# Row maxima of the first attention unit moved into the projection stage, and one ring of six PSUM banks for attention's scores

## The edit

The buffers of attention's scores (q, k, v, row maxima, causal mask, bounds) are allocated around both stages, in a new class `Scores`. In the projection stage, the first two units are loaded during sequences 1 to 3, and the first unit's 32 entries, with the turn of the first half of its maxima, are computed during the last sequence: TensorE puts one behind the second `kt` of an output and the others of its list behind the output, into banks 0 and 1, and VectorE reduces them between its subtractions. `FIRST_ROUND` and the loads ahead of it leave the attention stage. There, entries and transposed scores take their banks from one ring of six, in the order of the letters of `STEPS`, which are reordered; a bank is waited for by whoever used it last, the row maximum (`s_used`) or the exponential (`p_ready`). The FFN weights' maxima are taken in 12 overlapping pieces of 690 columns instead of 4 of 2,048; the first pieces wait until the projection weights are split, and the staging ring of these has 3 slots instead of 4. The reduction over partitions for the bound goes by a TensorE transpose and VectorE instead of GpSimd.

```diff
-def phase_qkv0(nc, psum, x_t, wq, wk, wv, q_dram, k_dram, v_dram, ffn_w, w_max):
+@dataclass
+class Scores:
...
+    def load_qk(self, eng, q_dram, k_dram, u, s, c, r, of_q, loaded):
+        dst = self.qst[s][:, c, :, :] if of_q else self.kst[s][:, :, c * CH:(c + 1) * CH]
+        src, part = (q_dram, (0, 0, 1)[r]) if of_q else (k_dram, (0, 1, 0)[r])
+        view = src[u, part].rearrange("(h d) t -> d h t", d=HD)[:, :, c * CH:(c + 1) * CH]
+        eng.dma_start(f32(dst[r * HD:(r + 1) * HD, :, :]), view).then_inc(loaded, 16)
+    def load_v(self, eng, v_dram, u, s, loaded):
+        eng.dma_start(self.vs[s][:, :, :], v_dram[u].rearrange("(t p) e -> p t e", p=P)).then_inc(loaded, 16)
...
+    def load_max(self, eng, s, c, loaded):
+        for part in range(2):
+            src = self.max_rows[part * HPG * CT:(part + 1) * HPG * CT, c, :]
+            row = 3 * HD + part
+            dst = f32(self.qst[s][row:row + 1, c, :, :]).rearrange("o g (t q) -> o (g t) q", q=P)
+            eng.dma_start(dst, src).then_inc(loaded, 16)
...
+    def reduce_rows(self, dve, bank, junk, c, tile, g):
+        n = P * (CT * c + tile + 1)
+        flat = len(bank.shape) == 2
+        view = lambda ap: ap if flat else ap.rearrange("p (a n) -> p a n", a=2)
+        col = g * CT + tile
+        return dve.tensor_tensor_reduce(view(junk[:, 0:n]), bank, view(self.causal[:, SEQ - n:SEQ]), 1.0, FLOOR,
+                                        ALU.add, ALU.max, self.rowmax[:, c, col:col + 1])
...
+    def negate_hi(self, dve, c):
+        return dve.tensor_scalar(self.negmax[:, c, 0, :], self.rowmax[:, c, :], -1.0, None, ALU.mult)
...
+    def turn(self, pe, bank, c, ident):
+        return pe.transpose(bank, f32(self.negmax[:, c, :, :]).rearrange("p a n -> p (a n)"), ident[:, :])
...
+def phase_qkv0(nc, psum, ident, x_t, wq, wk, wv, q_dram, k_dram, v_dram, ffn_w, first):
...
+    PIECES, LENGTH = 12, 690
+    STEP = (KT * HID - LENGTH) // (PIECES - 1)
...
-        stage = sb("p1_stage", [P, 4, KT * D // 2], F32)
...
-        raw = sb("p1_raw", [P, 2, KT * D], F32)
-        piece_max = sb("p1_piece_max", [P, 2, BATCH], F32)
+        piece_max = sb("p1_piece_max", [P, 2, PIECES], F32)
...
+        stage = sb("p1_stage", [P, 3, KT * D // 2], F32)
+        junk = first.junk[:, :, :].rearrange("p a n -> p (a n)").bitcast(F32)
+        raw = [ap[:, 0:LENGTH] for ap in (junk, first.vs[1][:, :, :].rearrange("p t e -> p (t e)"))]
...
+        ENTRIES = [(0, t, g) for t in range(CT) for g in range(HPG)] + [(1, t, g) for t in range(CT) for g in range(HPG)]
+        TURN = PER_UNIT + 5
+        ENTRIES.insert(TURN, (0, None, None))
+        QK_PLACES = [[]] + [[2 * o, 2 * o + 1] for o in range(2 * GROUPS - 1)]
+        V_PLACES = [[14, 15, 16], [17, 18], [19, 20, 21], [22, 23, 24]]
+        LAST_PLACES = [[25 + o] for o in range(2 * GROUPS)] + [[]] * CT
+        PLACES = [QK_PLACES + V_PLACES, LAST_PLACES]
...
+        def bank_of(k):
+            c, tile, _ = ENTRIES[k]
+            if tile is None:
+                return psum[0:2 * PER_UNIT, 0, 0:P]
+            n = P * (CT * c + tile + 1)
+            return psum[:, k % 2, 0:n] if c == 0 else psum[:, 0:2, 0:n // 2]
...
+                def load_pieces(b, c, k):
+                    for n in range(2):
+                        pool.wait_ge(piece_done, 8 * b + 4 * c + 2 * k + n + 1)
                         pool.sem_inc(passed, 1)
-                        n = raw_v[c].shape[2]
-                        pool.dma_start(raw[:, c, :].rearrange("p (k n) -> p k n", k=n), raw_v[c][b]).then_inc(raw_loaded[c], 16)
+                        pool.dma_start(raw[n], raw_v[n][bass.ds(P * STEP * (4 * b + 2 * c + k), P * LENGTH)].rearrange("(p m) -> p m", p=P)).then_inc(raw_loaded[n], 16)
+                def body(b, last):
+                    for c in range(2):
+                        if not last:
+                            load_pieces(b, c, 0)
                         if not (c and last):
                             pool.wait_ge(xt_lo, 8 * b + 4 * c + 4)
                             pool.sem_inc(passed, 1)
                             load_x(b + c, 1 - c)
+                        if not last:
+                            load_pieces(b, c, 1)
+                pool.wait_ge(w_done, n_w)
...
-                with sp.Fori(0, BATCH) as b:
+                def load_first(u, i):
+                    if i < QK_LOADS:
+                        first.load_qk(sp, q_dram, k_dram, u, u, i // 6, i % 3, i // 3 % 2 == 0, first_qk[u])
+                def stores(b, u, last=False):
+                    i = 0
                     for c in range(2):
                         for j in range(2 * GROUPS):
                             dst = (q_dram, k_dram)[j % 2]
                             dst_v = dst[bass.ds(4 * b + j // 2, 1), :, :, c * CH:(c + 1) * CH].rearrange("o s p t -> p (o s) t")
                             sp.wait_ge(qk_lo, 8 + 16 * b + 8 * c + j + 1)
                             sp.dma_start(dst_v, f32(qk_out[:, j % 4, :, :])).then_inc(qk_stored[j % 4], 16)
+                            if u is not None:
+                                load_first(u, i)
...
+                            sp.wait_ge(s_used, 2 + TURN + 1)
+                            first.load_max(sp, 0, 0, max_loaded)
+                def all_stored(b):
+                    for k in range(4):
...
+                all_stored(0)
+                stores(1, 0)
+                first.load_v(sp, v_dram, 0, 0, first_v)
+                stores(2, 1)
+                sp.wait_ge(piece_done, 2 + 2 * PIECES)
+                first.load_v(sp, v_dram, 1, 1, first_v)
+                stores(3, None, True)
+                all_stored(3)
+                for u in range(2):
+                    sp.wait_ge(first_qk[u], 16 * QK_LOADS)
+                sp.wait_ge(first_v, 16 * 2)
+                sp.wait_ge(max_loaded, 16 * 2)
             @block.tensor
             def _(pe):
...
+                def scores(k):
+                    c, tile, g = ENTRIES[k]
+                    if k == 0:
+                        pe.wait_ge(bound_step, 1)
+                        for n in range(2):
+                            mm = pe.transpose(psum[:, 0, n * P:(n + 1) * P], w_max_cols[:, n, :], ident[:, :])
+                        mm.then_inc(w_max_turned, 1)
+                        pe.wait_ge(first_qk[0], 16 * QK_LOADS)
+                        pe.wait_ge(const_done, CONSTS)
+                        pe.wait_ge(bound_step, 2)
+                    pe.wait_ge(s_used, k + 1 if k < PER_UNIT else k + 2)
+                    if tile is None:
+                        pe.wait_ge(nm_ready, 1)
+                        first.turn(pe, bank_of(k), c, ident).then_inc(s_ready, 1)
+                        return
+                    n = P * (CT * c + tile + 1)
+                    keys = n if c == 0 else n // 2
+                    for k0 in range(0, n, keys):
+                        bank = psum[:, k % 2 if c == 0 else k0 // keys, 0:keys]
+                        mm = pe.matmul(bank, first.qst[0][0:3 * HD, c, g, tile * P:(tile + 1) * P],
+                                       first.kst[0][0:3 * HD, g, k0:k0 + keys], start=True, stop=True)
...
                                     n += 1
+                                if last and kt == 1:
+                                    for k in PLACES[c][o][:1]:
+                                        scores(k)
                             mm.then_inc(proj, 1)
+                            if last:
+                                for k in PLACES[c][o][1:]:
+                                    scores(k)
...
+                def maximum(k):
+                    c, tile, g = ENTRIES[k]
+                    if k == 0:
+                        bounds()
+                    dve.wait_ge(s_ready, k + 1)
+                    if tile is None:
+                        dve.tensor_copy(first.max_rows[:, c, :], bank_of(k)).then_inc(s_used, 1)
...
+                    if c == 1:
+                        dve.wait_ge(s_used, k + 1)
+                    elif k >= 4 and k % 2 == 0:
...
+                        first.negate_lo(dve, c).then_inc(nm_ready, 1)
+                def pieces(b, c, k):
+                    for n in range(2):
+                        dve.wait_ge(raw_loaded[n], 64 * b + 32 * c + 16 * k + 16)
...
+                        dve.wait_ge(piece_done, 2 + 2 * PIECES)
+                        dve.tensor_reduce(w_max[:, :], piece_max[:, :, :], AX.X, ALU.max).then_inc(piece_done, 1)
+                        dve.wait_ge(piece_done, 2 + 2 * PIECES + 1)
+                        dve.tensor_copy(w_max_cols[:, :, :], w_max[:, :, None].to_broadcast([P, 2, P])).then_inc(bound_step, 1)
                     for c in range(2):
                         for j in range(2 * GROUPS):
+                            if last:
+                                for k in PLACES[c][j]:
+                                    maximum(k)
                             dve.wait_ge(qk_hi, 16 * b + 8 * c + j + 1)
```

(166 more changed lines are left out.)

186 lines of the change are left out of this document (115 added, 71 removed).

## The computation

```python
q = (x @ wq).reshape(B, S, H, hd).transpose(0, 2, 1, 3)     # x: 4 x 1024 x 512, f32
k = (x @ wk).reshape(B, S, H, hd).transpose(0, 2, 1, 3)
v = (x @ wv).reshape(B, S, H, hd).transpose(0, 2, 1, 3)
scores = jnp.einsum('bhqd,bhkd->bhqk', q, k) / jnp.sqrt(jnp.asarray(hd, x.dtype))
causal = jnp.tril(jnp.ones((S, S), dtype=bool))
scores = jnp.where(causal, scores, jnp.finfo(x.dtype).min)
attn = jax.nn.softmax(scores, axis=-1)
ctx = jnp.einsum('bhqk,bhkd->bhqd', attn, v)
...
# the FFN behind it: both weights are ternarized against a bound of their largest absolute value
delta = threshold * jnp.max(absW)
mask = absW > delta
```

## The kernel as it stood

| | |
|---|---|
| time, median of 3 | 2612.9 us (2611.81 to 2612.92) |
| profiled execution | 2613.73 us, span 2612.0 us, mean granted TensorE clock 0.965 |
| TensorE matmul busy | 2417.3 us, 93% |
| VectorE busy | 1224.1 us, 47% |
| ScalarE busy | 818.9 us, 31% |
| GpSimd busy | 902.0 us, 35% |
| DMA read and written in HBM | 161.50 MB and 92.27 MB |

### One profiled run, no edit

The page is one execution under the profiler, slowest core; times in us unless marked ns, Lnnn a source line. Parts: engine busy times, 40 slices in busy tenths (PEclk is TensorE's granted clock), DMA queues, the critical chain, the costliest instruction groups (busy, mean ns, idle before and its releaser), DMA issues. The chain is left out here.

```text
span 2612.0 us, 39827 instructions
## 1 busy us (share of the span) xinstructions
PE 2417.3 (93%) x12833; PEld 1800.0 (69%) x12833; DVE 1224.1 (47%) x2498; ACT 818.9 (31%) x1371; POOL 902.0 (35%) x1092
## 2 busy tenths in 40 slices
PE   7999699999999968689999996899999979999997
PEld 5888455555555526578888885688888858888886
DVE  3333477787777749811121113767766371111121
ACT  3222055555555541034444442111101112222221
POOL 0000155565665535323333333516243222222221
PEclk9999699999999988889999998899999989999999
DMA  6665735445445325410102102221312150000010
GB/s 244 225 225 193 190 80 141 109 111 140 112 109 138 85 71 187 171 46 30 64 16 80 53 28 85 97 97 65 119 41 97 48 182 33 32 32 32 32 33 32
DMA packets 154490, 255.29 MB, mean 98 GB/s; under 512 B 9649, under 2 KB 47537, under 8 KB 153905
## 3 DMA queue, kind: packets, MB, share of 16 engines
q1 hardware_dynamic: 137712, 208.20, 26.3%
q0 software_dynamic: 6144, 25.17, 2.9%
q10 hardware_dynamic: 10560, 20.97, 2.3%
HBM read 161.50 MB, written 92.27 MB: 97 GB/s over the span
## 5 line engine op out<-in xcount | busy, mean ns | idle before, releaser
L738 DVE CUSTOM_DVE_ANT_0 p_junk<-psum,p_causal 128x896 bf16<-128x896 f32 (+7 forms) x512 | 370.7, 752 | 156.6 <-PE psum L598 147.3
L701 ACT ACTIVATE p_probs<-psum 128x512 f32<-128x512 f32 (+1 forms) x640 | 331.3, 554 | 325.1 <-PE psum L609 319.3
L1150 POOL TENSOR_TENSOR p_h_lo<-p_h,p_h_hi 128x512 fp32r<-128x512 f32 x128 | 164.3, 1283 | 326.2 <-ACT p_h_hi L1179 326.2
L609 PE MATMUL psum<-p_qst,p_kst 98*128 98x512 f32 (+3 forms) x768 | 246.5, 385 | 16.1 <-ACT p_probs L701 10.8
L609 PEld LDWEIGHTS psum<-p_qst,p_kst 98*128 98x128 f32 x768 | 131.7, 190 | 169.9 <-ACT p_probs L701 84.8
L521 POOL TENSOR_SCALAR_AFFINE_SELECT p_probs<-p_probs 128x128 f32<-128x128 f32 x512 | 146.0, 305 | 262.5 <-ACT p_probs L701 261.6
L598 PE MATMUL psum<-p_kst,p_qst 96*128 96x512 f32 (+5 forms) x768 | 205.7, 369 | 20.1 <-DMA p_kst<-k_parts 16.5
L1803 POOL CAST p_h<-p_h 128x512 fp32r<-128x512 f16 x128 | 92.6, 723 | 372.6 <-ACT p_h L1827 372.6
L847 PE MATMUL psum<-p_xT_hi,tern 128*128 128x512 f32 x512 | 203.7, 398 | 1.4 <-DVE p_xT_lo L1249 1.4
L847 PE MATMUL psum<-p_xT,p_w_hi 128*128 128x512 f32 x512 | 203.3, 397 | 0.7 <-ACT p_xT L1814 0.7
L1218 PE MATMUL psum<-tern,p_h_hi 128*128 128x512 f32 x512 | 199.5, 390 | 1.7 <-POOL p_h_lo L1150 1.7
(11 more groups left out here) (184 smaller groups left out, 4636.6 us busy)
## 6 DMA issues: line engine op xcount, KB each, us to landing
p_qst<-q_parts SPq DMA_DIRECT2D x96, 256.0 KB, 4.5
p_kst<-k_parts SPq DMA_DIRECT2D x96, 256.0 KB, 6.5
q_parts<-p_qk_out SPq DMA_DIRECT2D x32, 512.0 KB, 2.8
k_parts<-p_qk_out SPq DMA_DIRECT2D x32, 512.0 KB, 2.7
ffn_x<-x SPq DMA_DIRECT2D x12, 1024.0 KB, 5.6
p_x<-in_x_t POOLq DMA_DIRECT2D x8, 1024.0 KB, 6.4
p_raw<-in_f_w POOLq DMA_DIRECT2D x8, 1024.0 KB, 7.8
v_rows<-p_v_out SPq DMA_DIRECT2D x32, 256.0 KB, 4.8
```

The costliest lines, as they stand in the source:

```text
L609: mm = pe.matmul(ST_BANKS[st % 2][:, col:col + CH - q0], kst[s][0:KD + 2, g, j * P:(j + 1) * P], qst[s][0:KD + 2, c, g, q0:CH], start=True ...
L701: act.activation(probs[:, n % 2, g, col:CH], ST_BANKS[st % 2][:, col:CH], ACT.Exp, scale=SM_SCALE).then_inc(p_ready, 1)
L738: dve.tensor_tensor_reduce(halves_of(junk[:, which, 0:n]), scores, halves_of(causal[:, SEQ - n:SEQ]), 1.0, FLOOR, ALU.add, ALU.max, rowmax ...
L1150: pool.tensor_tensor(h_lo[:, m % 2, :], h[:, m % 2, :], f32(h_hi[:, m % 2, :]), ALU.subtract).then_inc(hl_done, 1)
```

## Expected

The prediction took the kernel to be bound by no engine at the seam between projections and attention. From 2613 us it took 22 us for the seam and 8 us for attention: 2583 us, range 2563 to 2603 us.

## On the chip

The kernel now needs 1.7% less time.

| | before | after |
|---|---|---|
| time, median | 2612.91 us (2611.81 to 2613.28) | 2567.93 us (2566.99 to 2568.79) |
| ratio, 95% interval | | 0.9828 (0.9812 to 0.9843) |
| span of the profiled execution | 2612.0 us | 2566.3 us |
| TensorE matmul busy | 2417.3 us, 93% | 2397.7 us, 93% |
| TensorE weight loads busy | 1800.0 us, 69% | 1794.6 us, 70% |

The account below looks back on a forecast made before the run.

Parts of the forecast that it names:

- The seam: Between the last projection and regular attention: of some 43 us, 20.5 us would be left, 22 us gained.
- The half-clock stretch after the restart: TensorE's half clock once matmuls resume at the seam, over by 335 us before: should stay about as long.
- The start: At the kernel's start, later weight pieces free DMA but the staging ring is one slot shorter: counted as zero.
- The ring and the order inside attention: In attention, little to gain from TensorE's waits for exponentials: 0.5 us for each of 16 units, 8 us.
- The way to end slower: In attention, transposed scores wait for banks that row maxima hold: 2 us for each of 16 units, about 2623 us.

## Review

### Why the prediction was right, and which of its terms was too small

The time was forecast at 2583 us with a range of 2563 to 2603 us and came out at 2567.93 us: faster, as said, but the saving was 45 us where 30 us were forecast. The steps in turn:

**The seam was right in its sum, and less so in its terms.** The forecast was that of some 43 us between the last projection and the start of regular attention, 20.5 us would be left: 7.5 us of TensorE's own time for the moved entries, 5 us of waits for row maxima and 8 us without a matmul at the stage's end. Measured are 13.9 us by which the projections grew and 5.7 us from their end to the first transposed score, 19.6 us together. In the 13.9 us TensorE's recorded stalls for row maxima are 3.0 us and that for the bounds 0.7 us, so its own added work was some 10 us, more than the 7.5 us that the columns gave, and what was too small there was made good by the waits and the stage's end, which were counted too large. With the projection stage as changed, but attention's old banks and old order put back, the kernel took 2587.5 us against 2611.8 us before on the same chip: 24.3 us are this part's, of which 1.8 us come ahead of the first projection. That the entries are laced in is what pays: with the data loaded as early as in the changed kernel, but the entries in one row behind the last projection, the kernel took 2596.9 us, because with two banks TensorE and VectorE then take turns: 43.6 us, at a granted clock of 0.50 for all but the first 3 us or so. Inside the last sequence the same work took 14.7 us.

**The half-clock stretch after the restart stayed, as forecast.** It took from 326 us to somewhere in the 330 to 335 us window before, and from 300.6 us into the window at 310 us (0.85) after, 9 and 11 us or so. What went is the half clock ahead of it: 47.8 us in all before, 13.6 us after.

**The start was counted as zero and gave 1.8 us.** The first matmul began at 16.8 instead of 18.6 us. Why is not shown: before, the first MB of the FFN weights was issued at 4.5 us, after at 25.8 us, and the DMA share from 10 to 15 us fell from 0.91 to 0.05, but no run put that load back to 4.5 us. With only the wait for the projection weights taken out, so that the first two pieces go at 14.2 us and 14.9 us, the kernel took 2574.5 us, 6.5 us more (one of four runs only 1 us more): with three staging slots the second half of wk is issued only near 16 us, behind the pieces and the next chunk of x, and the second output waits 3.5 us for it. So with three slots holding these loads back is worth having; four slots were not tried.

**The ring and the order inside attention: the step that was mis-sized.** The forecast was 8 us, 0.5 us a unit, because TensorE's recorded waits for exponentials were only 8.2 us in nine units. Attention gave 20.5 us: 1.0 us in each of 14 steady units and 7.3 us in the last. Two things were wrong with that term. First, the 8.2 us are not spread evenly. In the eight steady units, 600 to 919.1 us, and in the last one:

```profile
PE psum L609 <- ACT p_probs L701: 3.5, 17, 0.3
PE psum L609 <- ACT p_probs L701: 4.6, 10, 0.5
```

So more than half of the waits stood in the last unit, where no entries fill TensorE while it waits for exponentials. It was treated like the others and went from 39.3 to 32.0 us; with the projection stage as changed and attention's old banks and order it took 37.9 us, with its granted clock at 1.00 instead of 0.96, so 5.9 us are the ring's and the order's. Second, in a steady unit the recorded waits, 0.4 us, were the wrong bound. A matmul's end is modelled, so a stall shows only past that modelled end; TensorE counted as busy for 38.7 of 39.4 us of a unit, and a 1.0 us saving was more than the 0.7 us of idle that one could see. The idle time before the weight loads of transposed scores hinted at more: 169.9 us on the page before, half of it behind exponentials, against 16.1 us before their matmuls. It is no measure of the saving either: it fell by 58 us, and that before the entries' weight loads grew by 47 us.

**The way to end slower that the forecast named is real, and the new order is what avoids it.** It said that transposed scores would wait for banks that row maxima hold, 2 us a unit, and the time would be 2623 us. With the ring of six and the old order of letters this happens: 41.5 us for a mean steady unit instead of 39.4, 2615.6 us in all. The new order with the old banks is worse still, 44.1 us a unit, 2659.2 us, since three scores in a row meet two banks. So neither half of attention's change saves anything by itself:

| attention, from the first transposed score to its last matmul | old order | new order |
|---|---|---|
| four banks for entries, two for transposed scores | 631.8 us | 702.6 us |
| one ring of six | 659.3 us | 611.9 us |

The ring costs 27.5 us with the old order and saves 90.7 us with the new one. The runs point to the distance between two uses of a bank as the mechanism: the letters must stand so that the row maximum (0.75 us mean, 1.2 us for the longest) or the exponential (0.55 us) of a bank's last user is over when the next comes. Putting three long entries next to each other in one of the ten steps, with all else as changed, took 30.5 us more, as much as two thirds of the whole saving. About half of that is lost in two later steps with unchanged letters, and only in every other unit, where the same letters meet other banks. Of the three orders that ran in the ring of six, the new one is also the only one that never leaves a bank of the ring unused ahead of a long entry; how much that alone gives was not tried.

**The main cause of the 45 us** is thus two parts that add up: 24.3 us from hiding the first unit's loads and entries in the projection stage, and 19.6 us from the ring of six together with the order that fits it; the 1.1 us that are missing lie between two times of the kernel before, 2612.9 and 2611.8 us. The last unit shows the same pattern: from 37.9 us with the old banks and order, the new order alone ends at 38.4 us, the ring alone at 35.6 us, and both at 32.0 us.

### What to carry to other kernels

When an order of instructions and a scheme of buffers were tuned together, change and judge them together: here each half alone made the kernel slower than with neither, and both together made it faster. Do not take TensorE's recorded idle time for the most that a stall can give back; compare the times from start to start. Look at the last unit of a pipeline by itself, also in the waits: a mean over all units hid what the last one lost. Where buffers form a ring and some uses take two side by side, count how often one is skipped. Work that needs two engines in turn hid well between the matmuls of another stage even with two buffers; in a row it cost three times as much.

### What the runs showed of the hardware

The same VectorE instruction, a multiplication of two 128x512 f32 tiles in SBUF, took 0.68 to 2.80 us (line 765 of the kernel before; duration ns min/median/max):

```profile
L765 DVE TENSOR_TENSOR p_o_out<-p_o_raw,p_recip x32: 684/1570/2801, 347.5 to 960.3; 128x512 f32<-128x512 f32 x32
```

Of the 32 instructions 16 took 2.45 to 2.80 us. Each of them started while GpSimd ran a tensor-tensor operation, and ended 0.55 us after that one's end. With the ring of six and the old order, the 2.08 us instruction at 612.28 us stands beside this one, and ends 0.55 us after it:

```profile
611.40 2.41 POOL L717 TENSOR_TENSOR p_below<-p_raw,tern 128x1024 f32<-128x1024 f32 x1 [0.18 <-POOL tern L714]
```

The other 16, beside GpSimd's mask operations or alone, took 0.68 to 0.69 us. So a row maximum that stands behind it comes up to 1.8 us late, and with it the bank; whether the order of letters was also fitted to this was not tried.
